# Attention and mixture of experts in one kernel: routing of four sequences at once instead of one, and the rank product in another place

## The diff under test

Choosing and ranking are done for a group of four sequences in every fourth round. The eight-wide maximum and index instructions are replaced by a maximum, a comparison with it and a comparison that keeps the first of equals, for the first and then for the second expert. Their steps are spread over two rounds, between the other work of VectorE. The rank product comes behind the last pair of probability-value products and the transposes, in the round after the choice; it adds up the earlier tiles of the group in the same bank, and a carried count of the groups before. The row buffer `z` has three buffers of four sequences in place of two of one. All rounds are written out, without a loop. Cut to its core:

```diff
+    GS = 4
+    GT = GS * TPS
+    GROUPS = NSEQ // GS
+    ZG = 3
...
-        z = [sb(f"z{u}", [P, TPS, ROW]) for u in range(2)]
+        z = [sb(f"z{v}", [P, GT, ROW]) for v in range(ZG)]
...
+        el = [sb(f"el{u}", [P, GT, E]) for u in range(2)]
+        top, place = sb("top", [P, GT, TOPK]), sb("place", [P, GT, TOPK])
+        equal, ordered = sb("equal", [P, TOPK, GT, E]), sb("ordered", [P, TOPK, GT, E])
+        picks = [sb(f"picks{u}", [P, GT, E], fp16) for u in range(2)]
+        carry = [sb(f"carry{u}", [P, E], fp16) for u in range(2)]
+        rank, rank_k = sb("rank", [P, GT, E]), sb("rank_k", [P, GT, TOPK, E])
...
-        LAST_STEP = 7
-        FIRST = LAST_STEP + 2 + LAST_STEP % 2
-        ROUNDS = NSEQ + LAST_STEP
+        ROUNDS = NSEQ + 9
+        CHOOSE_ROUND = GS + 5
+        RANK_ROUND = CHOOSE_ROUND + 1
         EARLY = 3
         def rounds(eng, body, split=None, delay=0):
...
-            def peeled(i):
-                body(lambda k: [(i - k, (i - k) % 2)] if 0 <= i - k < NSEQ else [])
-            for i in range(FIRST):
-                peeled(i)
+            def in_round(i):
+                body(lambda k: [(i - k, (i - k) % 2)] if 0 <= i - k < NSEQ else [],
+                     lambda k: [((i - k) // GS, (i - k) // GS % 2)] if (i - k) % GS == 0 and 0 <= i - k < NSEQ else [])
+            for i in range(ROUNDS):
+                in_round(i)
                 if split is not None and 0 <= i - delay < EARLY:
                     split(i - delay)
-            with eng.Fori(FIRST, NSEQ - 1, 2) as r:
-                for v in range(2):
-                    body(lambda k: [(r + (v - k), (v - k) % 2)])
-            for i in range(NSEQ, ROUNDS):
-                peeled(i)
...
+        def group_rows(buf, s):
+            return buf[s // GS % len(buf)][:, s % GS * TPS:(s % GS + 1) * TPS, :]
...
-                through(pe, rank_read, s - 4)
+                wait(pe, rank_read, (s - RANK_ROUND + 1) // GS + 1)
...
+            def ranks(g, u):
+                pe.wait_ge(picks_done, g + 1)
+                wait(pe, carry_done, g)
+                through(pe, xnT_done, g * GS + RANK_ROUND - 1)
+                through(pe, qkn_done, g * GS + RANK_ROUND - 2)
+                wait(pe, rank_read, g)
+                dst = f_bank[:, 0:GT * E]
                 nc.tensor.matmul(dst, before[:, :], picks[u][:, :, :].rearrange("p t e -> p (t e)"), start=True, stop=False)
-            def body(at):
+                for t in range(GT - 1):
+                    later = GT - 1 - t
+                    nc.tensor.matmul(f_bank[:, (t + 1) * E:GT * E].rearrange("p (t e) -> p t e", e=E), ones16[:, :],
+                                     picks[u][:, t:t + 1, :].broadcast_to((P, later, E)), start=False, stop=False)
+                nc.tensor.matmul(dst.rearrange("p (t e) -> p t e", e=E), ones16[:, :], carry[u][:, :].unsqueeze(1).broadcast_to((P, GT, E)),
+                                 start=False, stop=True).then_inc(rank_psum, 1)
+            def body(at, group):
...
-                for s, u in at(5):
-                    ranks(s, u)
                 for s, u in at(3):
                     pv(s, u, 3)
                 for s, u in at(2):
                     qk_transposes(s)
+                for g, u in group(RANK_ROUND):
+                    ranks(g, u)
...
-            pe.wait_ge(total_done, 1)
-            nc.tensor.matmul(bank[4][:, 0:E], ones16[:, :], total16[:, :], start=True, stop=True).then_inc(total_psum, 1)
+            pe.wait_ge(rank_read, GROUPS)
+            pe.wait_ge(carry_done, GROUPS)
+            nc.tensor.matmul(bank[4][:, 0:E], ones16[:, :], carry[GROUPS % 2][:, :], start=True, stop=True).then_inc(total_psum, 1)
...
-                wait(act, rows_sent[u], in_turn(s, u, 16 * TPS * TOPK) - 16 * TPS * TOPK)
-                wait(act, zT_psum, s - 1)
+                wait(act, rows_sent[s // GS % ZG], s // GS // ZG * 16 * GT * TOPK)
                 act.wait_ge(z_done, s + 1)
-                nc.scalar.copy(row_parts(z[u])[0], zf[:, :, :]).then_inc(z_high_done, 1)
+                nc.scalar.copy(row_parts(group_rows(z, s))[0], zf[:, :, :]).then_inc(z_high_done, 1)
...
+                wait(act, el_read, s // GS - 1)
+                nc.scalar.activation(group_rows(el, s).rearrange("p t e -> p (t e)"), b_bank[:, 0:TPS * E], ACT.Exp,
                                      scale=-1.0 / RS).then_inc(el_done, 1)
...
+            def send(g, u, n):
                 t, k = n // TOPK, n % TOPK
                 if n == 0:
+                    pool.wait_ge(z_marked, g + 1)
+                    pool.wait_ge(rows_done, g + 1)
                 nc.gpsimd.indirect_dma_start(out=sent_rows, out_offset=bass.IndirectOffsetOnAxis(ap=row_u[u][:, t, k:k + 1], axis=0),
+                                             in_=z[g % ZG][:, t, :], in_offset=None).then_inc(rows_sent[g % ZG], 16)
+            for g in range(GROUPS):
+                for n in range(GT * TOPK):
+                    send(g, g % 2, n)
...
+            def first_of_equals(g, u, k, part):
+                left = pr if k == 0 else pr_left
+                done = g * ROUTE_STEPS + 2 + 6 * k
+                dve.wait_ge(route_step, done + part)
+                spread = (P, GT, E)
+                if part == 0:
+                    nc.vector.reduce_max(top[:, :, k], left[:, :, :], AX.X).then_inc(route_step, 1)
                 if part == 1:
+                    nc.vector.tensor_tensor(equal[:, k, :, :], left[:, :, :], top[:, :, k:k + 1].broadcast_to(spread), ALU.is_equal).then_inc(route_step, 1)
+                if part == 2:
+                    nc.vector.tensor_tensor(ordered[:, k, :, :], equal[:, k, :, :], from_last[:, :].unsqueeze(1).broadcast_to(spread), ALU.mult).then_inc(route_step, 1)
+                if part == 3:
+                    nc.vector.reduce_max(place[:, :, k], ordered[:, k, :, :], AX.X).then_inc(route_step, 1)
+                if part == 4:
+                    nc.vector.tensor_tensor(chosen[u][:, :, k, :], ordered[:, k, :, :], place[:, :, k:k + 1].broadcast_to(spread), ALU.is_equal).then_inc(route_step, 1)
+            def choose(g, u, part):
+                steps = g * ROUTE_STEPS
+                if part == 1:
+                    dve.wait_ge(el_done, (g + 1) * GS)
                     nc.vector.tensor_scalar(den[:, :, :], el[u][:, :, :], 1.0, None, ALU.add).then_inc(route_step, 1)
                 if part == 2:
+                    dve.wait_ge(route_step, steps + 1)
                     nc.vector.reciprocal(pr[:, :, :], den[:, :, :]).then_inc(route_step, 1)
+                if 3 <= part <= 7:
+                    first_of_equals(g, u, 0, part - 3)
+                if part == 8:
+                    dve.wait_ge(route_step, steps + 7)
+                    nc.vector.scalar_tensor_tensor(pr_left[:, :, :], chosen[u][:, :, 0, :], -2.0, pr[:, :, :], ALU.mult, ALU.add).then_inc(route_step, 1)
+                if 9 <= part <= 13:
+                    first_of_equals(g, u, 1, part - 9)
+                if part == 11:
+                    nc.vector.scalar_tensor_tensor(wsum[:, :], top[:, :, 0], W_EPS, top[:, :, 1], ALU.add, ALU.add).then_inc(el_read, 1)
+                if part == 14:
+                    dve.wait_ge(route_step, steps + 13)
+                    nc.vector.tensor_tensor(picks[u][:, :, :], chosen[u][:, :, 0, :], chosen[u][:, :, 1, :], ALU.add).then_inc(picks_done, 1)
+                    dve.wait_ge(el_read, g + 1)
                     nc.vector.reciprocal(rw[:, :], wsum[:, :]).then_inc(route_step, 1)
+                    nc.vector.tensor_scalar(z[g % ZG][:, :, D + 1], place[:, :, 1], -1.0, float(E), ALU.mult, ALU.add)
+                    nc.vector.tensor_copy(z[g % ZG][:, :, D], token_no[:, g * GT:(g + 1) * GT]).then_inc(z_marked, 1)
+                if part == 15:
+                    dve.wait_ge(picks_done, g + 1)
+                    nc.vector.reduce_sum(group_sum[:, :], picks[u][:, :, :].rearrange("p t e -> p e t"), AX.X).then_inc(carry_step, 1)
+                    dve.wait_ge(route_step, steps + 14)
+                    nc.vector.tensor_tensor(gates[:, g * GT:(g + 1) * GT, :], top[:, :, :], rw[:, :].unsqueeze(2).broadcast_to((P, GT, TOPK)), ALU.mult)
+                    dve.wait_ge(carry_step, g + 1)
+                    wait(dve, rank_psum, g)
+                    nc.vector.tensor_tensor(carry[1 - u][:, :], carry[u][:, :], group_sum[:, :], ALU.add).then_inc(carry_done, 1)
+            def number(g, u, part):
                 if part == 1:
+                    dve.wait_ge(rank_psum, g + 1)
+                    nc.vector.tensor_tensor(rank[:, :, :], f_bank[:, 0:GT * E].rearrange("p (t e) -> p t e", t=GT),
+                                            region_row[:, :].unsqueeze(1).broadcast_to((P, GT, E)), ALU.add).then_inc(rank_read, 1)
                 if part == 2:
+                    dve.wait_ge(rank_read, g + 1)
```

(127 more changed lines are left out.)

31 lines of the change are left out of this document (3 added, 28 removed).

## The computation

```python
xn = layernorm(x) * ln_w + ln_b
q, k, v = split(xn @ w_qkv)               # 8 heads of 8
attn = softmax(causal(l2norm(q) @ l2norm(k).T * 8.0))
x = x + (attn @ v) @ w_out

h = layernorm(x)
normed = h * rsqrt(mean(h * h) + 1e-8) * norm_weight
shared = relu(normed @ sw1 + sb1) @ sw2 + sb2
probs = sigmoid(normed @ router_w.T)      # 8 experts
scores, idx = top_k(probs, 2)
w = scores / (sum(scores) + 1e-6)
routed = sum over the two of w * (relu(normed @ ew1[e] + eb1[e]) @ ew2[e] + eb2[e])
x = x + shared + routed
```

## Baseline

| | |
|---|---|
| three runs | 729.79, 723.40, 727.76 us, median 727.76 |
| the profiled execution | 727.46 us, span 725.6 us |
| busy in the span | PE 584.3 (81%), DVE 555.1 (77%), ACT 543.0 (75%), POOL 280.9 (39%) us |
| mean granted TensorE clock | 0.946 of full speed |

### Profiler output for the unedited kernel

How to read it: one execution, slowest core, us unless ns; L and a number is a source line. 1 busy time by engine, 2 the same in 40 slices (tenths; PEclk the granted TensorE clock), 3 DMA queues, 4 the chain that set the end, 5 groups by cost and what they waited for, 6 DMA issues and landing times.

```text
span 725.6 us, 22504 instructions
## 1 busy us (share of the span) xinstructions
PE 584.3 (81%) x6621; PEld 404.0 (56%) x6621; DVE 555.1 (77%) x2095; ACT 543.0 (75%) x1291; POOL 280.9 (39%) x317
## 2 busy tenths in 40 slices
PE   1798888888887888887599997999999999999000
PEld 0455555555555545554377775777777777777000
DVE  3578887888887888887788885888888878887276
ACT  3688777777886778785599995887888888886154
POOL 2013343334432443344400000566666666676300
PEclk9999999999999999999699999999999999999555
DMA  5101111111111111111662324576776677674598
GB/s 141 48 28 56 54 60 53 43 51 58 58 51 36 58 58 51 41 48 46 170 140 99 129 78 127 163 195 193 195 197 198 196 196 194 191 201 127 145 326 253
DMA packets 91345, 86.20 MB, mean 119 GB/s; under 512 B 9649, under 2 KB 72433, under 8 KB 91313
## 3 DMA queue, kind: packets, MB, share of 16 engines
q1 hardware_dynamic: 82224, 67.05, 33.7%
q0 software_dynamic: 9088, 18.76, 7.5%
HBM read 51.51 MB, written 30.07 MB: 112 GB/s over the span
## 4 chain that ended last, share of the span: by engine, by line
PE 51%; DVE 18%; issue 10%; ACT 9%; SPq 4%; DMA 4%; POOL 2%; DVEq 1%; ACTq 0%; POOLq 0%
PE bank L600 19%; PE bank L591 18%; PE bank L435 3%; ACT probs L653 3%; PE bank L479 3%; PE bank L448 3%; PE bank L581 2%; DVE qk L937 2%; SPq L400 2%; ACT nT L740 2%; DVE bn_f L883 2%; DVE topi L998 2%; DVE qkn L927 1%; DMA got<-out_rows 1%; PE bank L480 1%
## 5 line engine op out<-in xcount | busy, mean ns | idle before, releaser
L871 POOL DMA_INDIRECT out_rows<-y,dest x156 | 152.2, 976 | 168.7 <-DVE y L1133 129.6
L856 POOL DMA_INDIRECT sent_rows<-z,row_u x128 | 124.2, 970 | 229.3 <-DVE row_u L1034 199.7
L1128 DVE TENSOR_TENSOR hT<-hf,hT 128x512 f16<-128x512 f32 x220 | 150.8, 691 | 52.4 <-ACT hT L794 44.8
L793 ACT ACTIVATE hf<-bank,w_in 128x512 f32<-128x512 f32 x156 | 109.4, 701 | 44.4 <-PE bank L591 43.4
L653 ACT ACTIVATE probs<-bank 128x384 f32<-128x384 f32 x256 | 110.9, 489 | 1.3 <-PE bank L466 1.3
L600 PE MATMUL bank<-w_in,hT 128*128 128x128 f16 x1872 | 110.9, 219 | 1.0 <-issue 1.0
L591 PE MATMUL bank<-xsT,w_in 128*128 128x512 f16 x468 | 109.1, 383 | 1.1 <-DVE xsT L1144 1.1
L794 ACT ACTIVATE hT<-bank,w_in 128x512 f16<-128x512 f32 x156 | 110.0, 705 | 0.0
L600 PEld LDWEIGHTS bank<-w_in,hT 128*128 128x128 f16 x1872 | 106.2, 98 | 1.4 <-issue 1.2
L591 PEld LDWEIGHTS bank<-xsT,w_in 128*128 128x128 f16 x468 | 44.5, 99 | 48.6 <-issue 2.2
L479 PE MATMUL bank<-probs,vx 128*32 128x256 f32 x512 | 62.2, 399 | 0.0
(11 more groups left out here) (150 smaller groups left out, 1092.8 us busy)
## 6 DMA issues: line engine op xcount, KB each, us to landing
w_in<-w_parts SPq DMA_DIRECT2D x39, 320.0 KB
xs<-sent_rows SPq DMA_DIRECT2D x39, 260.0 KB
w_in<-w_parts SPq DMA_DIRECT2D x39, 258.0 KB
got<-out_rows SPq DMA_DIRECT2D x32, 256.0 KB, 4.5
x_all<-in_L_attn_x_dram SPq DMA_DIRECT2D x32, 128.0 KB
nT_all<-nT SPq DMA_DIRECT2D x32, 128.0 KB
out_dram<-x_all SPq DMA_DIRECT2D x16, 256.0 KB, 4.3
w_parts<-w_in SPq DMA_DIRECT2D x8, 320.0 KB, 2.6
```

Source lines behind the costliest of these rows:

```text
L793: nc.scalar.activation(hf[:, c, :], bank[c][:, :], ACT.Relu, bias=bias)
L856: nc.gpsimd.indirect_dma_start(out=sent_rows, out_offset=bass.IndirectOffsetOnAxis(ap=row_u[u][:, t, k:k + 1], axis=0), in_=z[u][:, t, :], ...
L871: nc.gpsimd.indirect_dma_start(out=out_rows, out_offset=bass.IndirectOffsetOnAxis(ap=dest[u][:, t:t + 1], axis=0), in_=y[u][:, t, :], in_o ...
L1128: nc.vector.tensor_tensor(hT[u][:, 1, c, :], hf[:, c, :], hT[u][:, 0, c, :], ALU.subtract).then_inc(h_low_done, 1)
```

## A guess before measuring

The prediction took TensorE and VectorE in turn to set the round, TensorE waiting 1.6 us for late picks. 1.0 us less over some 29 full rounds made 29 us, 728 to 699 us; range 683 to 714, faster 0.91.

## Measured

Run time went down by 4.6%.

The changed kernel takes 694.07 us (692.23 to 695.37, four runs) against 726.06 us; the ratio is 0.954, 95% interval 0.951 to 0.957. It is 32 us faster, against 29 forecast. (The 726.06 us are the median of four runs; one more was added to the three given above.)

What follows compares the result with a forecast made beforehand.

Steps and rivals of the forecast that it cites:

- the unrolled code: In the 22 rounds that were a loop: fetching them might stop an engine 2 us a round, giving about 742 us.
- 9.90 us for a round: Length of each of the 32 attention and routing rounds before the change, from one rank product to the next.
- TensorE's wait should go: In the rounds: TensorE's 1.57 us stand at the rank product, 36.0 us over 22 rounds, was to vanish.
- The rank product comes a whole round after its picks: In the grouped rounds: picks are ready a round before the rank product, so TensorE need not wait for them.
- The forecast of 1 us in four rounds: Cost in every fourth round: eight more small products and one wait for the read of the ranks, some 1 us.
- 25 instructions of about 240 ns in the place of 92, 6 us for 12: VectorE's routing over four rounds: fewer, wider instructions, 0.25 us from start to start, take 6 us instead of 12.
- A floor of 8.3 us: In each round: TensorE's own work sets the least time, 8.3 us, with ScalarE close behind at 7.8.
- about 8.9 us a round: Expected length of the changed rounds, with the engines coupled as they are.
- 29 us in all: Total gain forecast: 1.0 us less over some 29 full rounds, taking 728 to 699 us.
- The last rounds and the expert stage keep their time: After the full rounds: a saved wait and a longer chain of choices about cancel; the expert stage does the same work.
- The wait of `z` on the sent rows: In the last rounds: this wait, 1.22 us once, was to go.

## Looking back

### Why the prediction was right in its time and wrong in its largest cause

**The main cause.** Of the 32.0 us, 20.7 come from writing out the loop of rounds: with that edit alone the kernel took 706.0 us against 726.7 (the median of the kernel before in that comparison). The other 11.9 us (706.0 to 694.1) come from choosing and ranking in groups of four, and the new place of the rank product takes part of that back: with the product in its old place the grouped kernel took 687.0 us, so grouping is worth 19.0 us there and the move costs 7.1. Grouping here includes what came with it, the steps spread over two rounds and the three row buffers, which were not tried apart.

**Why the loop cost.** Rounds in the loop lasted 9.88 and 10.29 us in turn, 10.09 on average, and 9.31 written out, with the same work. Written out but with the filler instructions that the loop had behind its register waits (eleven a round on VectorE, one each on TensorE, GpSimd and SyncE) they lasted 9.64 us, and the kernel took 726.5 us, 20.5 us more than written out without them and 2.1 us less than with the loop in the same comparison. So 0.33 us of a round are the fillers. The step from 9.64 to 9.88 us is the remainder: waits and addresses from registers are what else the loop has in a round, but that was not isolated. The 0.41 us in every second round go with the turn of the loop. The kernel with fillers has them in all 39 rounds and in the waits of the last ones, 3.2 us of them behind the last copy of `qkT`, which is part of why its total comes back nearly in full though its round does not. It also had three rounds of about 11 us, which the one without fillers had not (in the profiled executions); 4 us of the 20.5 lie in these. The kernel before had two such rounds, with the ones behind them some 3.3 us of the 20.7.

**The failed step: the written-out code was taken for a risk only.** The prediction called "the unrolled code" the strongest way to a slower kernel, at 2 us a round, and what the loop itself cost had no term in its sum. Writing it out gave 20.7 us. The prediction also took 9.90 us for a round, from one distance between rank products; that is the shorter of two in turn, and the mean is 10.09. Its own trace had the sign: at each turn VectorE stands 0.30 us with no engine to wait for. Two rows of the kernel before (timeline of VectorE, "issue" where no engine is waited for):

```profile
218.87 0.25 DVE L889 BATCH_NORM_AGGREGATE mv_f<-bn_f 128x2 f32<-128x6 f32 x2
219.41 0.76 DVE L937 TENSOR_TENSOR qk<-qkn,qk 128x256 f16<-128x256 f32 x2 [0.30 <-issue]
```

**"TensorE's wait should go": it did, but it was not worth its length.** The prediction read TensorE's 1.6 us a round of waiting for the picks, ahead of the rank product, as what bound the kernel. The wait was a symptom of a late VectorE. Writing out the loop cut it to 1.0 us with the product where it was. Moving the product behind the last value products and the transposes, alone, gave 6.9 us with the loop and 6.5 without, not the 36 us of the wait: without the loop, TensorE then stood for VectorE at the transposes (0.64 us) and at the read of the ranks (0.37 us). The 6.9 us are a little low, as the clock fell in more rounds there.

**"The rank product comes a whole round after its picks": true, and so its new place was a cost.** The prediction gave the place behind the value products no price. Once picks are a round old nothing is won by going late, and the read of the ranks heads VectorE's queue with the centring of `zf` behind it: VectorE stands 0.98 us and the round lasts 9.59 us; with the product in its old place it stands 0.23 us and the round lasts 8.84. The forecast of 1 us in four rounds, for eight more products and the read of the ranks, had the size (9.59 against 8.53), but its count is wrong: a group takes nine products where four sequences took eight, and the nine fill about 0.4 us of TensorE (161.94 to 162.34 us). The cost is the wait for the read, and eight rounds of 0.75 us are 6.0 of the 7.1 us that the old place gives back.

**25 instructions of about 240 ns in the place of 92, 6 us for 12: the work was nearly right, its worth was not asked for apart.** Most 64-wide instructions took 209 to 225 ns, and VectorE's busy time fell by 39.6 us against the kernel with only the loop written out. That is 1.2 us a round, where the forecast comes to 1.5. `picks` took 169 ns for 16 columns and 210 ns for 64. The Trainium skill, page "VectorE: DVE Perf Modes", section "The TRN2 errata", says that an instruction that reads SBUF pays a fixed time whatever its width; the trace agrees, by those two times. The way of choosing does not matter: with the eight-wide maximum and index, within the group, the kernel took 694.8 us and VectorE was busy for 512.4 us instead of 509.4. How much of grouping's gain is VectorE's saved time is shown in part only: putting 30.3 us of VectorE work back cost 8.0 us, 1.0 and 0.3 us in the two rounds that hold choices and nothing in the other two. That the picks are a round old when TensorE needs them is the likely rest; it was not isolated.

**A floor of 8.3 us, about 8.9 us a round, 29 us in all: the number was right, the total by luck.** The average is 8.87 us, and the shortest full rounds last 8.47 to 8.54. The step from the floor to 8.9 was not worked out from anything. What was forecast for the routing alone, 1.0 us a round, came as 0.78 us from the loop, in its 22 rounds, and 0.44 us from grouping and the new place together: a gain left out and one overpriced met in the sum.

**The last rounds and the expert stage keep their time: right.** From the last copy of `qkT` to the expert stage 26.9 became 27.6 us, and from there to the end 367.5 became 366.7. The wait of `z` on the sent rows went, as forecast; it had been there four times and not once, 4.3 us in all.

### What to carry to other kernels

An instruction that the profile does not count as busy still takes its engine's time: where an engine with little idle time heads the chain of each round, compare a round in a loop with the same round written out before pricing anything else. A long wait names who was late, not what its removal is worth; look for the next place where the two engines meet. When data become ready a round earlier, place their use where its reader has nothing urgent queued behind it, and not as late as possible.

### What the runs showed of the hardware that was not expected

- A filler behind a wait costs VectorE about 0.06 us where the instructions follow each other (1.03 against 0.86 us over three of them), and 0.33 us a round for eleven, with no row in the profile. TensorE, GpSimd and SyncE had one a round as well, and their part was not taken apart.
- A turn of the loop of two rounds costs 0.41 us, of which 0.30 shows as idle time. The Trainium skill, page "Advanced Engine Details and Errata", section "Control Flow Timing", has about 51 ns for a branch and 108 ns for a compare with a branch; the measured turn holds more than that.
- A longer loop body is not cheaper: ten rounds in the body took 735.5 us against 728.6 with two, in the same comparison, and at its one jump back VectorE stood 2.87 us instead of 0.30.
- Written out, the code is fetched without visible cost: with the loop written out and nothing else, the two instruction queues moved 0.49 and 0.25 MB instead of 0.25 and 0.14, and nearly all its full rounds followed each other at 9.31 us.
- The reciprocal grows much more with its width than the other instructions: 238 ns for 16 columns, 540 ns for 64. Lines of VectorE, the first of the kernel before, the others after:

```profile
L991 DVE RECIPROCAL pr<-den 128x16 f32<-128x16 f32 x22 | 5.2, 238 | 0.1
...
L1012 DVE RECIPROCAL pr<-den 128x64 f32<-128x64 f32 x5 | 2.7, 540 | 0.0
...
L1024 DVE TENSOR_TENSOR picks<-chosen 128x64 f16<-128x64 f32 x6 | 1.3, 210 | 0.0
```

- The granted clock falls for a round now and then. After, it was 0.53 from 236 to 247 us, near the lower of the two levels (1.2 of 2.4 GHz), following a stretch in which TensorE was busy for 8.74 of 10 us, and that round took 11.19 us. Windows (columns PE, PEld, DVE, ACT and POOL busy, granted clock, DMA share, GB/s):

```profile
225.00:235.00 10.00, 8.74 (x103) 5.38 (x102) 6.62 (x25) 8.05 (x28) 0.00 (x0) 1.00 0.09 28
236.00:247.00 11.00, 11.00 (x88) 6.95 (x87) 6.02 (x24) 7.55 (x22) 7.61 (x8) 0.53 0.21 68
```
